# Softplus by a table function, the nearest word's index by a second maximum, and a re-placed schedule, in an eight-core vector-quantisation and Mamba kernel

**Profile.** The page is one execution under the profiler, slowest core; times in us unless marked ns, Lnnn a source line. Parts: engine busy times, 40 slices in busy tenths (PEclk is TensorE's granted clock), DMA queues, the critical chain, the costliest instruction groups (busy, mean ns, idle before and its releaser), DMA issues.

```text
span 592.2 us, 5065 instructions; the slowest of 8 cores (583.9 to 592.2 us)
## 1 busy us (share of the span) xinstructions
PE 408.9 (69%) x1373; PEld 140.1 (24%) x1378; DVE 516.1 (87%) x448; ACT 331.8 (56%) x418; POOL 427.4 (72%) x252
## 2 busy tenths in 40 slices
PE   7989889777997369824792578277876772555583
PEld 7843222134422113200120022012221210010020
DVE  3566899983898789999999999999999999999973
ACT  4323798781667457882477247726853694234412
POOL 0100149497798998999769986997999999886631
PEclk9788878755878669965787578679877895557597
DMA  7201122978410563158436832793058136910201
GB/s 188 73 1 71 22 87 44 186 171 233 156 35 4 148 194 120 37 121 237 144 112 174 250 108 59 204 235 111 35 148 251 68 108 169 289 40 12 98 0 71
DMA packets 23156, 71.28 MB, mean 120 GB/s; under 512 B 3156, under 2 KB 3668, under 8 KB 22616
## 3 DMA queue, kind: packets, MB, share of 16 engines
q1 hardware_dynamic: 22400, 69.48, 41.2%
q10 hardware_dynamic: 728, 1.48, 0.9%
HBM read 53.12 MB, written 12.06 MB: 110 GB/s over the span
## 4 chain that ended last, share of the span: by engine, by line
DVE 54%; PE 19%; POOL 8%; ACT 6%; DMA 5%; issue 5%; SPq 2%; DVEq 0%; ACTq 0%; POOLq 0%
DVE state L1396 31%; DVE banks L1377 17%; PE banks L1671 3%; DMA dtq<-dt_scratch 3%; POOL state L746 3%; PE banks L1636 2%; DVE state L1391 2%; DMA cg<-c_halves_scratch 2%; PE banks L1745 1%; PE banks L1691 1%; ACT decays L1094 1%; PE banks L1606 1%; SPq L535 1%; DMA xt<-in_x 1%; PE banks L1791 1%
## 5 line engine op out<-in xcount | busy, mean ns | idle before, releaser
L746 POOL TENSOR_TENSOR state<-state,cg 128x1024 f32<-128x1024 f32 x127 | 296.7, 2355 | 48.0 <-DVE state L1396 33.5
L1396 DVE TENSOR_TENSOR_SCAN state<-decays,banks 128x1024 f32<-128x1024 f32 x112 | 256.0, 2286 | 4.3 <-ACT decays L1094 0.6
L1094 ACT ACTIVATE decays<-dtq,a_neg 128x1024 f32<-128x1024 f32 x112 | 124.8, 1141 | 123.7 <-DMA dtq<-dt_scratch 80.4
L1377 DVE TENSOR_TENSOR banks<-banks,uq 128x1024 f32<-128x1024 f32 x112 | 138.0, 1232 | 11.4 <-PE banks L1764 3.4
L1797 PE MATMUL banks<-state,late_w 128*32 128x512 f32 x448 | 79.0, 789 | 39.7 <-POOL state L746 39.5
L1764 PE MATMUL banks<-bcs,late_w 32*128 32x512 f32 x112 | 44.9, 888 | 78.9 <-DVE banks L1377 78.9
L1562 PE MATMUL banks<-xs,wtap 128*128 128x512 f32 x64 | 35.3, 698 | 3.9 <-ACTq L1003 2.9
L1764 PEld LDWEIGHTS banks<-bcs,late_w 32*128 32x128 f32 x112 | 11.0, 238 | 106.9 <-DVE banks L1377 102.3
L1797 PEld LDWEIGHTS banks<-state,late_w 128*32 128x32 f32 x448 | 10.1, 123 | 103.6 <-POOL state L746 81.3
L437 POOL TENSOR_SCALAR close<-best 128x2 f32<-128x2 f32 x7 | 1.5, 221 | 35.2 <-DVE where L1297 35.0
L721 POOL TENSOR_TENSOR gt<-gt,rs 128x512 f32<-128x512 f32 x2 | 2.5, 1266 | 32.8 <-DVE xs L1331 32.8
(11 more groups left out here) (257 smaller groups left out, 668.3 us busy)
## 6 DMA issues: line engine op xcount, KB each, us to landing
dtq<-dt_scratch SPq DMA_DIRECT2D x28, 512.0 KB, 6.9
uq<-u_scratch SPq DMA_DIRECT2D x28, 512.0 KB, 7.2
cg<-c_scratch SPq DMA_DIRECT2D x28, 512.0 KB, 5.1
xs<-xn SPq DMA_DIRECT2D x14, 256.0 KB, 3.7
x_scratch<-xt SPq DMA_DIRECT2D x2, 1024.0 KB, 5.3
cg<-c_halves_scratch SPq DMA_DIRECT2D x4, 512.0 KB, 7.7
xn<-x_scratch SPq DMA_DIRECT2D x2, 1024.0 KB, 7.1
dt_scratch<-rl SPq DMA_DIRECT2D x7, 256.0 KB, 2.1
```

Source lines behind the costliest of these rows:

```text
L746: pool.tensor_tensor(v, v, cg[:, k % C_SLOTS, :], ALU.mult).then_inc(gated, 1)
L1094: act.activation(decays[:, n % DECAYS, :], dtq[:, g % NQ, :], ACT.Exp, scale=a_neg[:, g:g + 1]).then_inc(decayed, 1)
L1377: dve.tensor_tensor(product, bp, uq[:, g % NQ, :], ALU.mult).then_inc(bx_done, 1)
L1396: dve.tensor_tensor_scan(state[:, n % STATES, :], decays[:, n % DECAYS, :], product, 0.0, ALU.mult, ALU.add).then_inc(scanned, 1)
```

**Old kernel.**

| what | value |
| --- | --- |
| median of three runs | 594.02 us (589.6 to 596.02) |
| span of the profiled execution (slowest core, core 2) | 592.2 us |
| spans of the eight cores | 583.9 to 592.2 us |
| VectorE busy | 516.1 us (87%) |
| GpSimd busy | 427.4 us (72%) |
| TensorE busy (matmul) | 408.9 us (69%) |
| ScalarE busy | 331.8 us (56%) |
| mean granted TensorE clock, core 2 | 0.753 |

**Reference program.**

```python
x = x + _L0(_gn(x), negative_dict)        # x: (16, 256, 32, 32), _gn: group norm
x = x + _L1(_gn(x), ...)
# _L0, per pixel:
sim = einsum('bchw,nc->bnhw', f / |f|, d / |d|)        # 256 words
index = argmin((1 - sim) * 0.5)                        # first of equals
out = negative_dict[index] if min_dist < 0.625 else f
# _L1: layer norm over channels, then four chunks of 64 channels, each through mamba:
xc = silu(conv1d(x @ in_proj) + conv_b)
dt = softplus(xc @ x_proj_dt @ dt_proj + dt_proj_b)
h  = exp(dt * A) * h + (dt * xc) * B                   # 1024 steps, 16 states
y  = ((h * C).sum(states) + xc * D) * silu(z)
# then out_proj, skip, layer norm, projection
```

**Modification.**

- Softplus was Abs, Relu, Exp and Ln on ScalarE (with two Identity passes for a rounding term) and three operations of 128 x 1024 on GpSimd (of 128 x 512 on VectorE in the prologue). It is now one `ACT.Softplus` for each half, read from PSUM, with a load of its table ahead of it: three table loads a chunk where there were two.
- The index was `max` and `max_index` on VectorE. It is now `max`, then equal-to-the-maximum times a descending number (on GpSimd in the loop, on VectorE in the prologue), then a second `max`.
- In the prologue the second half's scaling and writing to `xs` goes to GpSimd, `a_square1` on TensorE goes ahead of the first conv and behind `set_next`, the conv's second half goes to the end, and the second `rsqrt` (`a_rs1`) stands behind the softplus. The second half of dt in the first chunk is made by ScalarE at half step 1 in place of GpSimd at 7.
- The second image's front steps are placed anew over chunks 0 to 2.

```diff
-ACT_SEQ = {3: ["post_keep"], 8: ["prep_silu", "prep_raw0", "prep_raw1"],
-           9: ["prep_dt_exp", "post_take0", "post_take1"], 11: ["prep_dt_one", "prep_dt_ln"],
+ACT_SEQ = {3: ["post_keep"], 8: ["prep_silu"], 9: ["prep_softplus"], 11: ["post_take0", "post_take1"],
            13: ["prep_bc0", "prep_bc1"]}
-POOL_SEQ = {4: [...], 15: ["prep_lost", "prep_add", "prep_dt", "prep_u"]}
+POOL_SEQ = {4: [...], 15: ["prep_u"]}
-PE_BATCH = {(0, 22): ["w_sum", "c_mean0"], (0, 24): ["a_norm0"], (0, 27): ["a_sim00"],
+PE_BATCH = {(0, 18): ["w_sum"], (0, 22): ["c_mean0", "a_norm0", "a_norm1"], (0, 23): ["a_sim00"],
...
-DVE_BATCH = {(0, 31): ["a_pick0"], (1, 1): ["a_pick1"], (1, 5): ["a_pick2"], (1, 7): ["a_pick3"],
-             (1, 14): ["a_mix00"], (1, 21): ["a_mix01", "a_mix10", "a_mix11"], (1, 24): ["a_gm1"]}
+DVE_BATCH = {(0, 27): ["a_pick0"], (0, 31): ["a_pick1"], (1, 0): ["a_code0"], (1, 1): ["a_pick2"], (1, 3): ["a_code1"],
+             (1, 4): ["a_pick3"], (1, 7): ["a_code2"], (1, 9): ["a_code3"], (1, 20): ["a_mix00"],
+             (1, 22): ["a_mix01"], (1, 25): ["a_mix10"], (1, 27): ["a_mix11"], (2, 6): ["a_gm1"]}
...
-POOL_CHUNK0 = {7: ["first_dt1"], 19: ["prep_add", "prep_lost", "prep_dt"], 20: ["prep_u"]}
+POOL_CHUNK0 = {7: ["first_u1"], 19: ["prep_u"]}
-ACT_CHUNK0 = {0: ["first_silu"], 3: ["first_raw1", "first_bc1"], 5: ["first_xn1"], 9: ["prep_silu"],
-              15: ["prep_raw0"], 16: ["prep_raw1", "prep_dt_exp", "prep_dt_ln", "prep_dt_one"], ...}
+ACT_CHUNK0 = {1: ["first_silu", "first_softplus"], 2: ["first_xn0"], 3: ["first_bc1"], 5: ["first_xn1"], 13: ["prep_silu"],
+              16: ["prep_softplus"], ...}
...
+            def softplus(bank, use, h, ready):
+                act.wait_ge(m_full[bank], use)
+                act.activation(dt[:, h * HALF:(h + 1) * HALF], mb[:, bank, :], ACT.Softplus,
+                               bias=col[:, C_DTB + h:C_DTB + h + 1]).then_inc(dt_copied, 1)
+                act.wait_ge(dt_copied, ready)
+                act.sem_inc(m_free[bank], 1)
...
+                elif name == "prep_softplus":
+                    act.preload_act_table_set("softplus")
+                    stored(act, m)
+                    for q in range(2):
+                        softplus(*banks(kind, b, (f"prep_raw{q}", c)), q, 2 * m + q + 1)
                     act.preload_act_table_set("natural_log_exp_and_others")
...
 -            for name in (..., "a_msq0", "a_rs0", "a_msq1", "a_rs1"):
+            for name in (..., "a_msq0", "a_rs0", "a_msq1"):
                 do(name, "pro", -1, 0)
             act.preload_act_table_set("silu_and_others")
             do("set_silu0", "pro", -1, NC - 1)
+            for name in ("set_softplus", "set_bc0"):
+                do(name, "pro", -1, NC - 1)
             act.preload_act_table_set("natural_log_exp_and_others")
-            for name in ("prep_raw0", "set_exp0", "set_ln0", "set_bc0"):
-                do(name, "pro", -1, NC - 1)
-            do("a_xn0", "pro", -1, 0)
+            do("a_rs1", "pro", -1, 0)
...
+                elif name.startswith("a_same"):          # GpSimd
+                    i = int(name[-1])
+                    pool.wait_ge(picked, 4 * t + i + 1)
+                    for k in range(2):
+                        last = pool.tensor_scalar(sim[i][:, k, :], sim[i][:, k, :], best[:, i, k, 0:1], None, ALU.is_equal)
+                    last.then_inc(equalled, 1)
+                    pool.wait_ge(equalled, i + 1)
+                    pool.tensor_tensor(sim[i], sim[i], numbers..., ALU.mult).then_inc(marked, 1)
...
+                elif name.startswith("a_code"):          # VectorE
+                    dve.wait_ge(marked, 4 * t + i + 1)
+                    for k in range(2):
+                        last = dve.max(code[:, i, k, :], sim[i][:, k, :])
+                    last.then_inc(coded, 1)
```

More of the change, by code:

```diff
@@ new lines @@
+ACT_BATCH = {(0, 18): ["w_sum"], (0, 19): ["a_affine00"], (0, 20): ["a_affine01"], (0, 21): ["c_sq0"],
[7 rows of a table added]
+DVE_BATCH = {(0, 27): ["a_pick0"], (0, 31): ["a_pick1"], (1, 0): ["a_code0"], (1, 1): ["a_pick2"], (1, 3): ["a_code1"],
+             (1, 4): ["a_pick3"], (1, 7): ["a_code2"], (1, 9): ["a_code3"], (1, 20): ["a_mix00"],
+             (1, 22): ["a_mix01"], (1, 25): ["a_mix10"], (1, 27): ["a_mix11"], (2, 6): ["a_gm1"]}
+POOL_BATCH = {(0, 15): ["a_newton0"], (0, 25): ["w_less"], (0, 28): ["a_same0"], (0, 31): ["a_same1"],
[5 rows of a table added]
@@ L88 @@
+SP_BATCH = {(0, 10): ["xs3"], (0, 12): ["x2_back", "x_in"], (2, 4): ["out"], (2, 24): ["xs0"],
             (3, 3): ["out_wait"], (3, 10): ["x2_store", "xs2"], (3, 16): ["xs1"]}
-PE_CHUNK0 = {0: ["first_z", "first_bc1"], 1: ["first_raw1"], 8: ["prep_xc0", "prep_xc1"], 11: ["prep_z"],
+PE_CHUNK0 = {0: ["first_z", "first_raw1", "first_bc1"], 8: ["prep_xc0", "prep_xc1"], 11: ["prep_z"],
              13: ["prep_raw0"], 15: ["prep_raw1"], 20: ["prep_bc"]}
-ACT_CHUNK0 = {0: ["first_silu"], 3: ["first_raw1", "first_bc1"], 5: ["first_xn1"], 9: ["prep_silu"],
-              15: ["prep_raw0"], 16: ["prep_raw1", "prep_dt_exp", "prep_dt_ln", "prep_dt_one"], 20: ["prep_bc0"],
+ACT_CHUNK0 = {1: ["first_silu", "first_softplus"], 2: ["first_xn0"], 3: ["first_bc1"], 5: ["first_xn1"], 13: ["prep_silu"],
+              16: ["prep_softplus"], 20: ["prep_bc0"],
@@ L163 @@
                "set_busy16", "a_group1", "set_busy18"]
-            + ["a_" + w for w in STATS] + ["prep_xc0", "prep_raw0", "set_bc0", "prep_xc1", "set_next"])
+            + ["a_" + w for w in STATS[:3]] + ["set_next", "a_square1", "prep_xc0", "prep_raw0", "set_bc0", "prep_xc1"])
 class Banks:
@@ L172, in __init__ @@
         uses = [u for n in PE_FIRST for u in bank_use(n, NC - 1 if n.startswith("prep") else 0)]
-        self.note("pro", [({"prep_xc1": KEPT, "set_next": 1}.get(key[0], i % PSUM_BANKS), key) for i, (_, key) in enumerate(uses)])
+        self.note("pro", [(KEPT if key[0] == "prep_xc1" else i % PSUM_BANKS, key) for i, (_, key) in enumerate(uses)])
         for kind in (FIRST, LOOP, LAST):
@@ L238, in build @@
         xs = sb("xs", [P, NC, L + PAD + 1])
[L239 to L245, removed]
+        u = sb("u", [P, L])
+        dt = sb("dt", [P, L])
+        yy = sb("yy", [P, L])
         carry = sb("carry", [P, NQ, NG])
@@ L262, in build @@
         best = sb("best", [P, 4, 2, 8])
-        where = sb("where", [P, 4, 2, 8], U32)
         close = sb("close", [P, 2])
-        which = sb("which", [P, 2])
+        code = sb("code", [P, 4, 2, 8])
         index = sb("index", [P, NT], BF16)
@@ L377, in build @@
         rn_done = sem("pixel_norm")
-        v_pick = sem("dve_pick")
-        which_link = sem("nearest_steps")
+        picked, marked, coded = sem("best_found"), sem("best_marked"), sem("best_numbered")
+        equalled, close_done = sem("best_equalled"), sem("best_is_close")
         index_done = sem("nearest_index")
@@ L426, in await_x, with may_number @@
                 eng.wait_ge(s_x, 16 * t)
-        def number_nearest(eng, link, i, t):
-            eng.wait_ge(v_pick, 2 * (4 * t + i) + 2)
+        def may_number(eng, i, t):
+            eng.wait_ge(coded, 4 * t + i + 1)
             hold_here(eng)
@@ L436, in number_nearest @@
             hold_here(eng)
[L437 to L440, removed]
         block = ctx.enter_context(nc.Block())
@@ L542, in do @@
                     store_first_c(1)
-                elif name == "first_xs2":
-                    load_chunk(2, 0, "pro", -1)
+                elif name.startswith("first_xs"):
+                    load_chunk(int(name[-1]), 0, "pro", -1)
                 elif name == "x2_back":
@@ L704, in do @@
                     pool.tensor_tensor(res[:, mm, cut], res[:, mm, cut], cd[:, mm, cut], ALU.add).then_inc(c_added, 1)
-                elif name.startswith("a_which"):
-                    number_nearest(pool, chain(which_link, 2 * (4 * t + int(name[-1]))), int(name[-1]), t)
+                elif name.startswith("a_same"):
+                    pool.wait_ge(picked, 4 * t + int(name[-1]) + 1)
+                    i = int(name[-1])
[3 more added lines that the diff above has]
+                    pool.wait_ge(equalled, i + 1)
+                    pool.tensor_tensor(sim[i], sim[i], numbers.unsqueeze(1).broadcast_to((P, 2, WORDS)),
+                                       ALU.mult).then_inc(marked, 1)
+                elif name.startswith("a_which"):
+                    i = int(name[-1])
+                    may_number(pool, i, t)
+                    pool.tensor_scalar(close[:], best[:, i, :, 0], -1.25, None, ALU.is_gt).then_inc(close_done, 1)
+                    pool.wait_ge(close_done, 4 * t + i + (0 if t else 1))
+                    pool.tensor_tensor(index[:, 2 * i:2 * i + 2], code[:, i, :, 0], close[:], ALU.mult).then_inc(index_done, 1)
                 elif name.startswith("a_x2"):
@@ L717, in do @@
                     h = int(name[-1])
+                    cut = slice(h * HALF, (h + 1) * HALF)
```

(125 more changed lines are left out.)

59 lines of the change are left out of this document (9 added, 50 removed), and 34 rows, old and new, of tables (ACT_BATCH, PE_BATCH, POOL_BATCH).

**Effect.** New time over old: 1.0089, so slower.

The changed kernel takes 598.0 us (median of 12 runs, 594.76 to 600.83) against 593.51 us (median of 12) for the kernel before on the same chip. The ratio is 1.0089, with a 95% interval of 1.0059 to 1.0119: slower by 0.9%, some 5 us. The ratio leaves out executions in a slower state of the chip (here one of the kernel before, 603.0 us), so it is not quite the quotient of the medians.

What follows compares the result with a forecast made beforehand. From about 75 us on, VectorE's multiply and scan were taken to set the time. Gains of 4 (prologue) + 8 + 4 (first-image gaps) = 16 us gave 578 us, range 568 to 590.

Steps and rivals of the forecast that it cites:

- The sum of the three gains: Whole kernel: 4 us in the prologue, 8 us at 120 to 150 and 4 us at 150 to 240 make 16 us.
- way to a slower kernel: All chunks: table loads hold decays back and first-image stalls only move, giving 605 us; slower by over 1% had chance 0.06.
- the stalls only move: First image: VectorE's stalls merely move with the new placement of steps; part of the 605 us case, no size of its own.
- No gain in the second image: Second image: VectorE is busy 29.30 of 30 us and its multiply and scan are unchanged, so no gain.
- Prologue, 4 us earlier: Ahead of the first scan: one Softplus and the second rsqrt off the path make it net 4 us earlier.
- The change shortens it, starts the similarities four half steps earlier: First image: the chain behind the first similarity row gets shorter and starts earlier, cutting a 9.6 us wait.
- 8 us of the gap at 120 to 150: First image, 120 to 150 us: of 11 us that VectorE loses there, 8 us are won.
- late chain: First image, behind the 9.6 us similarity wait: GpSimd's extra operations, dt's late second half and the late C load.
- 4 us of the gaps at 150 to 240: First image, 150 to 240 us: 4 us of VectorE's losses are won; 4.4 us were lost at 180 to 210.
- table loads holding decays back: ScalarE, each of seven chunks: three table loads, with Softplus waiting for TensorE, delay decays beyond their lead by 2 to 3 us.

**Why the prediction was wrong.**

The prediction was 578 us, 16 us less than before; it came out some 5 us slower (598.0 us, a ratio of 1.0089 to the kernel before). The main cause is the new placement of steps, which made two things late, at about the same price.

In the first chunk, chunk 1's `xs` load was issued behind the first loads of dt and u, and chunk 1's silu was put four half steps later on ScalarE. TensorE waited 6.37 us for the load, and B's spreading for the second half of the columns, which stands behind conv, z and raw dt on TensorE, came late: VectorE's 9th multiply started at 107.7 us instead of 102.3 (median core), though the first had started 1.3 us earlier. With load and silu put back, and nothing else, the 9th started at 100.9 us, and the ratio fell from 1.0089 to 1.0014 (592.92 us, interval 0.9979 to 1.0049). In chunks 2 and 3 the second image's front part stood later than before: put back alone it gave 594.45 us (1.0020, 0.9986 to 1.0053). With front part and load (but not the silu) put back the kernel took 589.61 us (0.9937, 0.9902 to 0.9973), less than the kernel before.

Point by point:

- **The sum of the three gains, 4 + 8 + 4 = 16 us.** This is the step that failed: it added gains alone and put the price of the new placement at nothing. Counted by VectorE's multiplies in the median core, the gains were 1.3 us ahead of the first multiply, 3.9 in the second half of chunk 0 and 6.7 in chunk 1, 11.9 us in all. Against them stand 6.7 us lost in the first half of chunk 0, 5.2 in chunk 2 and 2.4 in chunk 3, 14.3 us. The prediction named this only as half of its way to a slower kernel (the stalls only move), without a size of its own.
- **No gain in the second image.** Right. From its first to its last multiply it takes 228.0 us in both kernels, though GpSimd's share of busy time fell from 72% to 65%. But the row that it read for this, VectorE busy 29.30 of 30 us from 240 to 270, lies in chunk 2 of the first image. The second image starts at 336 us; from 360 to 480 VectorE is busy 29.0 to 29.3 us of 30 in both kernels, so the conclusion stands. What was missed is that the row showed a full stretch of the first image, with something to lose.
- **Prologue, 4 us earlier.** The steps named came out as forecast. From the silu to dt it is 2.1 us instead of 5.7, Softplus took 0.69 us, and most of its 1.28 us table load ran beside TensorE's raw dt. The second rsqrt left the path: from the first conv to the silu it is 2.0 us instead of 3.3. From the first conv to the first multiply all eight cores take 8.9 us, where the median core took 13.2, so 4.3 us were won. But the first conv itself starts 3.0 us later in the median core (61.7 for 58.7), for which the sum had no term, and the first multiply comes only 1.3 us earlier. By the trace half of the 3.0 us is one step: VectorE now takes both of the second image's channel sums ahead of the first variance, where it took one of them before (in six of the eight cores it is 10.9 to 11.0 us from the affine step to the conv, instead of 9.4). What made up the other half stays open.
- **"The change shortens it, starts the similarities four half steps earlier"; 8 us of the gap at 120 to 150.** Half came: VectorE is busy 22.39 us there instead of 18.27, and the second half of chunk 0 is 3.9 us shorter (2.5 us when its first half is not late). The late chain that the prediction named was there (in the kernel before, the load of C until 117.8 us and GpSimd's multiply and dt steps until 129.7) and is gone. Another one took its place: the wait for the first similarity row fell only from 9.6 to 7.0 us in one core and from 7.2 to 7.1 in another. In the slowest core the second image's x landed at 117.6 us, 32 norm products in one block held TensorE until 130.3, and the row came at 138.1, while the maximum had been moved forward by four half steps and waited for it. And the wait was not worth its length. With the maximum moved back behind two more scans it vanished, but the kernel took 596.56 us (1.0081), the same, as the second row, GpSimd's marking and the sums behind it were no earlier (4.4 us of new waits).
- **4 us of the gaps at 150 to 240.** Won, and more: 6.7 us in chunk 1. But the freed time came from moving steps to chunk 2, which VectorE had filled before (29.30 of 30 us from 240 to 270 us, afterwards 24.72). There centring products came right behind their inputs, and in chunk 3 TensorE waited 7.13 us for the second image's first `xs`. With those steps put back, chunks 2 and 3 fell from 65.9 and 60.5 us to 60.6 and 57.9, and chunk 1 gave all of its 6.7 us back.
- **The way to a slower kernel, 605 us: table loads holding decays back, and stalls that only move.** The first half did not happen: VectorE waits 1.5 us for decays in the whole changed kernel, and a steady chunk takes 57.9 us in both. The second half did, as the first point says. Nor are the loads an idle threat: two more of them a chunk raised the ratio to 1.0241 (605.82 us), with 4.0 to 5.9 us of that in chunk 2, where ScalarE also has the moved front part and VectorE waited 5.8 us for a decay.

The Trainium skill, "ScalarE: Activation LUTs", section "What ACT_TABLE_LOAD costs", gives 1283 ns for the load and a drain of about 1380 ns with it, 2.66 us a switch. The trace agrees with the first number (1.28 us) and not with the sum: silu ended at 65.30, the load ran from 65.40 to 66.68 and Softplus started at 66.70, so a switch cost 1.4 us here. The same skill, "TensorE: Matmul & The Clock Gate", section "The mechanism", says that matmuls start and end in program order. The trace agrees: the 1.1 us matmul that spreads B started at 107.01, only behind z and raw dt, though what it needs itself was there from 100.3 us on: its rows of B had been copied by 90.4 us, and the 8th multiply freed its banks at 100.3.

What stays open besides: what Softplus and the index by a second maximum are worth each by themselves, and what one table load a chunk costs. No kernel separated them. All edits together (load, silu and front part) were not run either.

**What to carry to other kernels.**

In a static schedule in which engines take their work in order, a gap in one stretch is no gain until the stretch that receives the moved work is priced too: list for each moved step its inputs' arrival, what stands behind it on its own engine, and what the bottleneck engine needs next from there. A load or a matmul that seems off the path becomes the path when something cheap and urgent, here the 1 us spreading of B, stands behind it. And the length of a wait is an upper bound: remove it in thought, and look at which input of the next step comes last.

**What the runs showed of the hardware that was not expected.**

A switch of ScalarE's table cost 1.28 us and 0.1 us of gap here, with no drain to be seen. Two such loads more in each of seven chunks, 18 us of ScalarE in all, raised the ratio to the kernel before from 1.0089 to 1.0241, most of it in one chunk of seven: 4.0 to 5.9 us there for 2.6 us of loads (cores 0 to 3). The 1 MB load of the second image's x took 12.8 us from issue to landing in a stretch where the DMA engines were 91% busy (90 to 120 us), and 12.5 us in the kernel before, where it was issued 7 us later: issuing it earlier brought it forward but not faster.
